# The memory loop with its first layer by tokens, weight turns in its waits, and idle products in the preparation

### What is the reference?

```python
def _mlp(params, h):
    for w1, w2 in params:
        h = h + jax.nn.gelu(h @ w1) @ w2
    return h
def step(carry, x_t):
    params, mom = carry
    k = _l2norm(x_t @ Wk)
    v = x_t @ Wv
    lr = MAX_LR * jnp.mean(jax.nn.sigmoid(x_t @ w_lr), axis=1)
    forget = jnp.mean(jax.nn.sigmoid(x_t @ w_forget), axis=1)
    eta = jnp.mean(jax.nn.sigmoid(x_t @ w_eta), axis=1)
    g = grad_fn(params, k, v)            # of mean((_mlp(p, k) - v) ** 2), per image
    new_mom = eta * mom - lr * g
    new_params = params * (1.0 - forget) + new_mom
```

### Which lines change?

The first layer's product is turned around: keys are the stationary operand, so z0, u0, its slope and dz0 have tokens on the partitions. u0 is therefore transposed and evicted (`u0_e`) ahead of h1, and used as it is in its gradient; the learning rate goes into `dh_tok` instead. The turns of the weights move to other places in the step, and the Gram product and its scaling go to the step's start. Initial weights, and turned ones, come from the parameters and are spread by GpSimd, so that step 0 has no update, no turn of weights and no scaling of momenta; the first gradients overwrite the PSUM banks in place of a clearing. The coefficients' products move from the preparation into step 0, the K projection comes before the gates', the Q projection later, and idle bf16 products of 512 columns (`fill`) stand at several places of the preparation and of step 0. Left out below are the parameter layout, the declarations and unchanged copies.

```diff
@@ -301,6 +306,22 @@
...
+            def initial(by_block, block, done):
+                pool.tensor_copy(by_block, block.unsqueeze(1).broadcast_to(by_block.shape)).then_inc(sem(done), 1)
+
+            def initial_turned(m, block):
+                pool.tensor_scalar(by_pair(wd[:, m, :]), block.unsqueeze(1).broadcast_to([P, J, E1]), -0.5, None, ALU.mult)\
+                    .then_inc(sem("w_turned"), 1)
+
+            pool.wait_ge(sem("param_in"), 16)
+            initial(by_image_cols(we[:, 0, :]), par("mats_e")[:, 0:C], "w20_new")
+            initial(by_image_cols(we[:, 2, :]), par("mats_e")[:, C:2 * C], "w21_new")
+            initial(by_image_cols(we[:, 1, :]), par("w11_turned"), "w_turned")
+            initial(by_pair(w10), par("w1_0"), "w10_new")
+            initial(by_pair(w11), par("w1_1"), "w11_new")
+            initial_turned(0, par("w20_turned"))
+            initial_turned(2, par("w21_turned"))
+
             pool.wait_ge(sem("coef_ready"), 1)
             for t in range(NS):
                 def kept_hidden(m, new):
@@ -329,6 +350,7 @@
 
                 slope_factor(0, "z0_sq", "u0_ready", "factor0")
                 kept_hidden(0, "w20_new")
+                kept_channels(qe[:, 1, :], w11, "w11_new", t + 1)
                 slope_factor(1, "z1_sq", "u1_ready", "factor1")
                 kept_channels(q10, w10, "w10_new", t + 1)
                 pool.wait_ge(sem("tanh0"), t + 1)
@@ -336,7 +358,6 @@
                 pool.wait_ge(sem("factor0"), t + 1)
                 pool.wait_ge(sem("pool_link"), 5 * t + 5)
                 pool.tensor_tensor(z_p[:, 0, :], z_t0[:, 1, :], z_g[:, 0, :], ALU.mult).then_inc(sem("slope0"), 1)
-                kept_channels(qe[:, 1, :], w11, "w11_new", t + 1)
                 kept_hidden(2, "w21_new")
...
@@ -413,17 +434,14 @@
             act.wait_ge(sem("nvar"), 1)
             act.activation(nsm[:, 2, :], nsm[:, 1, :], ACT.Sqrt, bias=cst("eps")).then_inc(sem("nstd"), 1)
             act.preload_act_table_set("gelu_apprx_tanh_and_others")
+            act.wait_ge(sem("kq_done"), 1)
+            act.activation(sq[:, :, :], ps[:, 2:4, :], ACT.Square).then_inc(sem("kq_sq"), 1)
+            act.activation(kraw[:, :], psf[:, 2 * BANK:4 * BANK], ACT.Copy).then_inc(sem("kraw"), 1)
             act.wait_ge(sem("gate_done"), 1)
             act.activation(gates[:, :], psf[0:6, 0:POS], ACT.Tanh, scale=0.5).then_inc(sem("gate_sig"), 1)
-
-            act.wait_ge(sem("kq_done"), 1)
-            act.activation(sq[:, :, :], ps[:, 2:4, :], ACT.Square).then_inc(sem("kq_sq"), 1)
             act.preload_act_table_set("sqrt_and_others")
-            act.activation(kraw[:, :], psf[:, 2 * BANK:4 * BANK], ACT.Copy).then_inc(sem("kraw"), 1)
             act.wait_ge(sem("kq_sum"), 1)
-            act.activation(k_inv[:, :], ps[:, 0, 0:2 * J * BH], ACT.Sqrt).then_inc(sem("kq_norm"), 1)
-            act.wait_ge(sem("kq_done"), 2)
-            act.activation(sq[:, :, :], ps[:, 4:6, :], ACT.Square).then_inc(sem("kq_sq"), 1)
+            act.activation(k_inv[:, :], ps[:, 4, 0:2 * J * BH], ACT.Sqrt).then_inc(sem("kq_norm"), 1)
 
             act.wait_ge(sem("pool_set"), POOL_SET["bd"])
             act.wait_ge(sem("v_done"), 1)
@@ -431,6 +449,8 @@
                 act.activation(v_neg[:, :].rearrange("p (t j g w) -> p g t j w", t=NS, j=J, g=BH)[64 * b2:64 * b2 + 64, b2],
                                psf[64 * b2:64 * b2 + 64, 6 * BANK:8 * BANK].rearrange("p (j t w) -> p t j w", j=J, t=NS),
                                ACT.Copy, scale=-1.0).then_inc(sem("v_ready"), 1)
+            act.wait_ge(sem("kq_done"), 2)
+            act.activation(sq[:, :, :], ps[:, 4:6, :], ACT.Square).then_inc(sem("kq_sq"), 1)
             act.activation(qraw[:, :], psf[:, 4 * BANK:6 * BANK], ACT.Copy).then_inc(sem("qraw"), 1)
             act.wait_ge(sem("kq_sum"), 2)
             act.activation(q_inv[:, :], ps[:, 0, 2 * J * BH:4 * J * BH], ACT.Sqrt).then_inc(sem("kq_norm"), 1)
@@ -451,33 +471,37 @@
 
                 def turned(bank, m, tp, cp, scale=1.0):
 
-                    act.wait_ge(sem(tp), t + 1)
+                    act.wait_ge(sem(tp), t)
                     act.activation(we[:, 1, :] if m == 1 else wd[:, m, :], ps[:, bank, :], ACT.Copy, scale=scale).then_inc(sem(cp), 1)
 
-                def evicted(out, bank, col, done, ready):
+                def evicted(out, bank, col, done, ready, scale=1.0):
 
                     act.wait_ge(sem(done), t + 1)
-                    act.activation(out, ps[:, bank, col:col + P], ACT.Copy).then_inc(sem(ready), 1)
+                    act.activation(out, ps[:, bank, col:col + P], ACT.Copy, scale=scale).then_inc(sem(ready), 1)
 
                 hidden(0, "z0_done", "u0_ready", "z0_sq")
+                evicted(u0_e[:, :], 6, 0, "u0_tp", "u0e_ready")
+                if t:
+                    turned(7, 0, "w20_tp", "w20_d", -0.5)
                 evicted(h1bd[:, :], 5, 0, "h1_ps", "h1_ready")
-                turned(6, 0, "w20_tp", "w20_d", -0.5)
+                if t:
+                    turned(6, 1, "w11_tp", "w11_e")
                 hidden(1, "z1_done", "u1_ready", "z1_sq")
-                turned(7, 2, "w21_tp", "w21_d", -0.5)
+                if t:
+                    turned(7, 2, "w21_tp", "w21_d", -0.5)
                 evicted(rbd[:, :], 5, 0, "h2_ps", "r_ready")
                 tanh(1, th1, "y1", "tanh1")
-                turned(6, 1, "w11_tp", "w11_e")
                 tanh(0, z_t0[:, 0, :], "y0", "tanh0")
 
                 act.wait_ge(sem("lr_tp"), t + 1)
-                act.activation(tok_lr[:, :, :], ps[:, 7, :].rearrange("p (s n) -> p s n", s=4), ACT.Copy,
+                act.activation(tok_lr[:, 0:3, :], ps[:, 6, 0:3 * P].rearrange("p (s n) -> p s n", s=3), ACT.Copy,
                                scale=lrn[:, t:t + 1]).then_inc(sem("tok_lr"), 1)
                 evicted(dhbd[:, :], 5, 0, "dh1_ps", "dh1_ready")
 
                 act.wait_ge(sem("raw_tp"), t + 1)
-                act.activation(tok_raw[:, 0:3, :], ps[:, 6, 0:3 * P].rearrange("p (s n) -> p s n", s=3), ACT.Copy)\
+                act.activation(tok_raw[:, 0:2, :], ps[:, 7, 0:2 * P].rearrange("p (s n) -> p s n", s=2), ACT.Copy)\
                    .then_inc(sem("tok_raw"), 1)
-                evicted(dh_tok[:, :], 7, 0, "dh1_tp", "dh_tok")
+                evicted(dh_tok[:, :], 6, 3 * P, "dh1_tp", "dh_tok", lrn[:, t:t + 1])
                 if t < NS - 1:
                     act.activation(ps[:, 5, 0:P], k_all[:, (t + 1) * P:(t + 2) * P], ACT.Copy).then_inc(sem("k_seed"), 1)
...
@@ -660,12 +684,6 @@
 
             group_norm(0)
 
-            for n, done in ((0, "kept_w20_new"), (1, "kept_w21_new")):
-                dve.tensor_copy(qe[:, 2 * n, :].rearrange("p (b d) -> p b d", b=8),
-                                par("mats_e")[:, n * C:(n + 1) * C].unsqueeze(1).broadcast_to([P, 8, C])).then_inc(sem(done), 1)
-            dve.tensor_copy(by_pair(qe[:, 1, :]), par("w1_1").unsqueeze(1).broadcast_to([P, J, E1])).then_inc(sem("kept_w11_new"), 1)
-            dve.tensor_copy(by_pair(q10), par("w1_0").unsqueeze(1).broadcast_to([P, J, E1])).then_inc(sem("kept_w10_new"), 1)
...
@@ -693,19 +711,16 @@
             dve.tensor_copy(hf[:, :].rearrange("p (n c) -> p n c", c=C),
                             q_inv[:, :].unsqueeze(2).broadcast_to([P, 2 * J * BH, C])).then_inc(sem("q_spread"), 1)
 
-            dve.wait_ge(sem("coef_ps"), 1)
-            for i, buf in ((0, eta_e), (1, keep_e)):
...
-            dve.tensor_copy(lrn[:, :], ps[:, 6, 384:384 + NS]).then_inc(sem("coef_ready"), 1)
-
-            dve.wait_ge(sem("coef_ready"), 1)
-            dve.wait_ge(sem("g21"), 1)
-            for grad in ("g20", "g11", "g10"):
-                dve.sem_inc(sem(grad), 1)
+            def coefficients():
...
+                dve.tensor_copy(lrn[:, :], ps[:, 1, 384:384 + NS]).then_inc(sem("coef_ready"), 1)
+                dve.wait_ge(sem("coef_ready"), 1)
 
...
-                updated(0, "w20_new", "g20", t + 1)
+                def gram_scaled():
+
+                    dve.wait_ge(sem("gram"), t + 1)
+                    dve.scalar_tensor_tensor(a_lr[:, :], ps[:, 7, 0:P], lrn[:, t:t + 1], cst("same_pair"), ALU.mult, ALU.mult)\
+                       .then_inc(sem("gram_lr"), 1)
+
+                if t:
+                    updated(0, "w20_new", "g20", t)
+                    if t < NS - 1:
+                        gram_scaled()
                 arg(0, "z0_sq", "y0")
-                updated(1, "w11_new", "g11", t + 1)
+                if t:
+                    updated(1, "w11_new", "g11", t)
+                    updated(2, "w21_new", "g21", t)
 
                 dve.wait_ge(sem("h1_ready"), t + 1)
                 dve.tensor_tensor(ps[:, 5, 0:P], ps[:, 5, 0:P], v_neg[:, t * P:(t + 1) * P], ALU.add).then_inc(sem("v_added"), 1)
-                updated(2, "w21_new", "g21", t + 1)
-                updated_w10(t + 1)
+                if t:
+                    updated_w10(t)
```

(254 more changed lines are left out.)

### What does the profiler show before the change?

One profiled execution on the slowest core, in us unless ns is written; L12 is line 12 of the kernel. 1 busy time (PEld: TensorE's weight loads), 2 busy tenths in 40 slices (PEclk: granted clock), 3 DMA queues, 4 the chain that ended last, 5 costly groups with the idle time before them and its releaser, 6 DMA issues.

```text
span 342.7 us, 7954 instructions
## 1 busy us (share of the span) xinstructions
PE 289.0 (84%) x3256; PEld 191.8 (56%) x3263; DVE 240.9 (70%) x446; ACT 150.3 (44%) x339; POOL 155.9 (45%) x223
## 2 busy tenths in 40 slices
PE   8798898999999999999999999799867569695573
PEld 3343275877777777777777777543335425234142
DVE  0716745557877787787877777654796997699954
ACT  2003482535555655555555655133208603983001
POOL 9000002546767866767677766200001651497401
PEclk9999998589999999999999999999999969878558
DMA  7100000000000000000000000000000000000001
GB/s 305 56 0 0 3 0 0 2 3 2 3 2 5 2 2 2 2 3 5 0 5 2 2 2 3 2 0 2 0 2 0 2 0 0 2 0 2 0 0 61
DMA packets 900, 4.12 MB, mean 12 GB/s; under 512 B 96, under 2 KB 96, under 8 KB 864
## 3 DMA queue, kind: packets, MB, share of 16 engines
q1 hardware_dynamic: 864, 3.62, 2.7%
HBM read 3.09 MB, written 0.52 MB: 11 GB/s over the span
## 4 chain that ended last, share of the span: by engine, by line
PE 59%; DVE 30%; issue 6%; ACT 4%; DVEq 0%; POOL 0%; ACTq 0%; POOLq 0%
PE ps L1085 12%; PE ps L1080 9%; PE ps L1095 7%; DVE arena_mem L714 7%; PE ps L934 4%; PE ps L1071 3%; PE ps L959 3%; PE ps L1057 3%; PE ps L994 3%; DVE rb L905 2%; PE ps L1144 2%; PE ps L1148 2%; DVE arena_att L820 2%; DVE arena_att L891 2%; PE ps L1194 1%
## 5 line engine op out<-in xcount | busy, mean ns | idle before, releaser
L323 POOL TENSOR_SCALAR z_e<-z_sq 128x128 f32<-128x128 f32 x32 | 9.6, 301 | 81.4 <-ACT z_sq L446 80.1
L934 PE MATMUL ps<-zero 128*128 128x512 bf16 x128 | 35.1, 427 | 4.9 <-DVE uf L840 2.9
L714 DVE TENSOR_TENSOR arena_mem<-ps,arena_mem 128x512 f32<-128x512 f32 x51 | 34.9, 685 | 5.9 <-PE ps L1095 5.4
L455 ACT ACTIVATE arena_mem<-ps 128x512 f32<-128x512 f32 x48 | 28.7, 598 | 19.7 <-PE ps L1085 17.8
L309 POOL TENSOR_TENSOR arena_mem<-arena_mem,keep_e 128x512 f32<-128x512 f32 x32 | 33.4, 1044 | 0.0
L317 POOL TENSOR_TENSOR arena_mem<-arena_mem,keep_d 128x512 f32<-128x512 f32 x32 | 33.3, 1041 | 0.0
L1085 PE MATMUL ps<-const_sb,arena_mem 128*128 128x128 f32 x192 | 32.9, 296 | 0.0
L1080 PE MATMUL ps<-act_u,arena_mem 128*64 128x16 f32 x512 | 21.3, 214 | 8.3 <-DVE arena_mem L714 8.3
L934 PEld LDWEIGHTS ps<-zero 128*128 128x128 bf16 x134 | 13.8, 109 | 25.7 <-issue 12.0
L1080 PEld LDWEIGHTS ps<-act_u,arena_mem 128*64 128x64 f32 x512 | 18.6, 141 | 13.6 <-issue 13.6
L1095 PE MATMUL ps<-arena_mem 32*128 32x128 f32 x512 | 23.9, 303 | 1.8
(11 more groups left out here) (271 smaller groups left out, 666.8 us busy)
## 6 DMA issues: line engine op xcount, KB each, us to landing
const_sb<-const SPq DMA_DIRECT2D x1, 897.5 KB, 5.3
param_sb<-param SPq DMA_DIRECT2D x1, 841.5 KB, 8.3
arena_conv<-band SPq DMA_DIRECT2D x1, 768.0 KB, 6.7
xs_sb<-xs SPq DMA_DIRECT2D x1, 512.0 KB, 3.6
out<-xh SPq DMA_DIRECT2D x2, 256.0 KB, 2.1
```

What stands on the lines that cost most here:

```text
L455: act.activation(we[:, 1, :] if m == 1 else wd[:, m, :], ps[:, bank, :], ACT.Copy, scale=scale).then_inc(sem(cp), 1)
L714: dve.tensor_tensor(by_pair(w11 if m == 1 else we[:, m, :]), momentum(m), by_pair(qe[:, m, :]), ALU.add)\
L934: pe.matmul(ps[:, bank, :], zero_bf[:, 0:P], zero_bf[:, :], start=True, stop=True)
```

### How fast was the old version?

| | |
|---|---|
| time, median of 3 runs | 349.4 us (345.1 to 362.5) |
| profiled execution, own time | 344.47 us |
| its span in the profile | 342.7 us |
| TensorE (PE) busy | 289.0 us, 84% of the span |
| VectorE (DVE) busy | 240.9 us, 70% |
| ScalarE (ACT) busy | 150.3 us, 44% |
| GpSimd (POOL) busy | 155.9 us, 45% |
| mean granted TensorE clock | 0.929 |

### What was predicted before the run?

The order of work on TensorE was taken to set the loop's time. Savings of 2 (start), 3 to 4 (step 0) and 2 to 3 us (other steps), summed as 8 off 344 to 349, gave 339 us; range 328 to 349, 8 times in 10.

### Faster or slower?

Slower: a run takes 18.1% more time than it did.

The changed kernel took 410.69 us (median of 4, 409.22 to 421.34), the kernel before 355.93 us beside it (345.1 to 362.5). The ratio is 1.181, interval 1.161 to 1.202: slower. The kernel before itself varies, beside the experiments from 345.0 to 393.8 us with a mean granted clock from 0.929 down to 0.773, and every ratio here compares the fastest runs of either kernel, for before those of 345 to 350 us.

What follows compares the result with a forecast made beforehand.

Steps and rivals of the forecast that it cites:

- steps 1 to 15 with 2 to 3 us saved: Third effect, the 15 steps behind step 0: an estimated 9.5 us each instead of 9.7, 2 to 3 us in all.
- 9.5 us a step: Memory loop behind step 0: step time estimated by walking through the queues, against 9.7 us before.
- The late wait: Late part of each loop step: br10 on VectorE was expected as the wait, within the estimated 9.5 us.
- The 0.50 us of a gradient: Loop step ahead of h2: the turn of w21 would no longer stand behind a gradient of 0.50 us.
- step 0 in 11 to 12 us: Second effect, step 0 without weight turns, scaling or updates: 11 to 12 us instead of 15.4, saving 3 to 4.
- the earlier start: First effect, preparation: less work ahead of the first gelu at 56.67, K projection first; 2 of 5.6 us credited.
- The way to the other side: Loop: u0's turn and eviction uncovered, steps 0.6 us or more longer, 353 us; slower by over 2% had chance 0.13.

### Why was the prediction wrong?

**The main cause: TensorE lost its full clock for most of the loop.** The forecast walked through the engines' queues, credited steps 1 to 15 with 2 to 3 us saved, and took every duration for that from steps that ran at a granted clock of 1.00. That the clock would stay there was taken for granted; this is the step that failed. In the changed kernel the clock was 0.50 (1.2 GHz) in step 1 and again from 127.3 to 287.8 us, and a step took 15.35 us there instead of 9.85. Steps 1 to 15 took 215.39 us instead of 151.90; these 63.5 us are the outcome (64.6 us of span). With idle products put into the waits of these steps, which make nothing, the kernel took 348.5 us instead of 410.7, with the clock at 1.00 from step 2 to the loop's end and the step unchanged at 9.85 us. That shows the cause.

**What made the clock fall.** The change made the waits of the step a little longer (0.71 us idle in a step instead of 0.57, with u0's turn and eviction and the late br10) and took a little work from it (153 of TensorE's instructions a step instead of 161, the slope's turn and half of the first sum's products among them). The two sides were tried apart. The kernel before, with nothing but a 0.31 us copy added behind its first gelu, fell to 0.50 in most of its loop and took 440.0 us. The changed kernel with one turn more a step took 356.0 us. The kernel before stood close to the edge already: its own executions took from 345.0 to 393.8 us, the longer ones at a lower mean clock. The Trainium skill, TensorE: Matmul & The Clock Gate, Part 1, says that the throttled state is the default and that activity releases it; these runs agree: added activity alone brought 410.7 down to 348.5 us. Not settled is which of the two sides decided in this change, and which feature of the work the clock follows. The busy time in the rows hardly differs (9.14 us of a 9.85 us step, 9.13 of 9.70 before), and the longest single wait even became shorter (0.29 us instead of 0.46). The same steps of the changed kernel ran at 1.00 from 89.7 to 127.3 us and at 0.50 behind it, and with br10 put ahead of one scaling on VectorE two executions of one kernel took 366.1 and 430.9 us.

**The size of the step was off as well: "9.5 us a step".** At the full clock the new step took 9.85 us, 0.16 us more than before. The late wait was rightly named: the first sum of the next z0 waits for br10, the momentum plus the kept weights, which VectorE makes behind dz1 and one scaling, and that wait and the later u0 are worth more than what left the chain. The 0.50 us of a gradient that were to leave the way to h2 did not leave the step: the gradient moved ahead of z1 and is 0.43 us of the chain there. So, the clock apart, the term was +2.4 us in 15 steps (15 times 0.16), not a gain of 2 to 3.

**The second: step 0 in 11 to 12 us.** From its gelu to the next it took 20.38 us at the half clock, where the kernel before, mostly at the half clock too, took 15.79, and 15.21 us in a run in which idle products held the clock at 1.00, of which about 1.2 us are those products. Turns, scaling and updates did leave it, but the coefficients moved into it, GpSimd waits for them (63.57 us, released by the last coefficient), and its two slope factors with two weight products between them take 4.7 us ahead of dz1. The forecast read what leaves TensorE and not what the other engines now had to do first.

**What held in part: the earlier start.** The preparation from the first projection's input to the first gelu became 2.3 us shorter (16.19 us instead of 18.52), where 2 us were credited. But this input came later, by 0.58 us in the profiled execution, whose first gelu was 1.75 us earlier, and by 1.7 to 2.1 us in four executions with the same preparation, whose first gelu came at 56.00 to 56.68 us, hardly before the 56.67 of the kernel before. What delays the input is not shown.

**The way to the other side was too small.** It had the step longer by 0.6 us and the time at 353 us. The longer step was real, its own cost 2.4 us; that it would take the clock with it, at 5.5 us a step, was not seen, although the page before showed one such fall (0.51 from 66 to 72 us). With idle products that held the clock through preparation and loop (seen in one profiled execution) the change came out at 344.3 us, ratio 0.998 to before: no gain showed, in place of 8 us, though the kernel before ran its own step 0 mostly at the half clock.

### What carries over to other kernels?

Where a loop of small products runs at the full clock with short waits, any change that lengthens a wait or takes work from TensorE has to be costed at both levels of the clock: in this loop a copy of 0.31 us a step cost about 94 us in all. Idle products that fit into waits were a cheap guard here: a step with them stayed at 9.85 us, while the same amount in a place without a wait made it 11.03 us and did not hold the clock throughout. When work leaves the critical engine in one stage, follow what the other engines must finish first in that stage: here GpSimd's two slope factors and two weight products, 4.7 us, held up step 0.

### What did the runs show of the hardware that was not expected?

The half clock lasted although TensorE had hardly any idle time in its rows: at 0.50 it shows 15.26 of 15.35 us busy in a step, this for 160 us, and in one execution with br10 moved ahead the clock stayed there for the whole loop. The Trainium skill, Trainium Kernel Development and Optimization, Performance Expectations, calls the busy time of products a bad measure of how near a kernel is to the roofline (the rate that the engine could reach), because they are pipelined. The rows agree that it is a bad measure, though here for another reason, the clock: the busy share was 99% where a step took 15.35 us and 93% where it took 9.85. One float32 turn of 128 columns more in each step separated 410.7 from 356.0 us.
